# A two-layer transformer kernel: where the second half of a residual product is computed, and how the last mixture's output is laid out

### What does this kernel compute?

```python
x = _layernorm(x + _L0_attn_ref(x, ...))        # class token + local window attention, 16 heads of 8
x = _layernorm(x + _L0_xattn_ref(x, ctx, ...))  # causal self attention + cross attention
x = _layernorm(x + _L0_ffn_ref(x, ...))         # 16 experts, each picks its 64 tokens of rms-normed rows
x = _layernorm(x + _L1_attn_ref(x, ...))        # gated recurrence, then a gated MLP (512 hidden):
    # x = x + y
    # hid = _linear(rmsnorm(x), w_fc, b_fc) * silu(_linear(rmsnorm(x), w_fcact, b_fcact))
    # return x + _linear(hid, w_out, b_out)
x = _layernorm(x + _L1_xattn_ref(x, ctx, ...))  # cross attention
x = _layernorm(x + _L1_ffn_ref(x, ...))         # 8 experts, top 2 of each token, 192 hidden each:
    # y = einsum(silu(x @ W1) * (x @ W3), W2);  out = sum over experts of y * comb
```

### Which lines change?

- Routing: the rows' three bf16 terms of six tiles are formed by POOL at the end of slot `S_OPEN`, those of the last two tiles after the lists are gathered; fillers are put into two slots and ahead of the last transposes.
- Experts: `F_EXPERT` goes from 1 to 0, so no fillers stand ahead of each expert's matmuls.
- MLP: `product` of the first half stands ahead of unit 5, its sum and norm between the later `hidden` blocks. `product` of the second half is issued in slot 1 of the second pipeline, its sum in slot 4, and its norm is done by ACT (scale and bias) in slot 12 in place of DVE; the table load for the exponential moves behind the barrier. The transposes of that half move from slot 10 to slot 21. The pipeline's first fillers go from 16 to 8.
- Last mixture: the output is accumulated with tokens on the partitions (the hidden block is the stationary operand, four matmuls of 128 columns a block), the residual comes in through an identity matmul, and the closing copy, transposes and addition go. The second half is normed and stored in two pairs of tiles.

```diff
-F_EXPERT = 1
+F_EXPERT = 0
...
-S_NORMED, S_NEEDED = 10, 32 - PRE
+S_PRODUCT, S_SUMMED, S_POWER, S_NORM, S_NORMED, S_NEEDED = 1, 4, 6, 12, 21, 32 - PRE
+F_SECOND = 8
...
+S_WARM, F_LAST = {238: 5, 240: 1}, 14
...
-    attention_pipeline(nc, m, jobs, "l1_", max_banks=2, cleared=True, side=lambda ctx: [router, last_norm, top2], then=top2, dve_first=True)
+    attention_pipeline(nc, m, jobs, "l1_", max_banks=2, cleared=True, side=lambda ctx: [router, last_norm, top2], then=top2, fill=F_SECOND,
+                       dve_first=True)
...
+        pool.wait_ge(part.pv_done, 11 * BATCH)
+        pool.wait_ge(part.m1_read, part.m1_no["routed", 1] + 1)
+        row_terms(link, 0, TILES - QT).then_inc(xnl_ready, 1)
+        pool.wait_ge(xnl_ready, 1)
+
+    def row_terms(link, lo, hi):
+
+        g, rem = nc.gpsimd, m.x[1][:, lo:hi, :]
+        link(g.tensor_tensor(xn[:, lo:hi], rem, row(m, "moe_norm").unsqueeze(1).broadcast_to([P, hi - lo, D]), ALU.mult))
+        link(g.tensor_copy(xnl[:, 0, lo:hi], xn[:, lo:hi]))
+        link(g.tensor_tensor(rem, xn[:, lo:hi], xnl[:, 0, lo:hi], ALU.subtract))
+        link(g.tensor_copy(xnl[:, 1, lo:hi], rem))
+        return g.tensor_tensor(xnl[:, 2, lo:hi], rem, xnl[:, 1, lo:hi], ALU.subtract)
...
         pool.wait_ge(part.xs_ready, BATCH)
-        pool.wait_ge(part.pv_done, 9 * BATCH)
-        link(g.tensor_tensor(xn, m.x[1][:, :, :], row(m, "moe_norm").unsqueeze(1).broadcast_to([P, TILES, D]), ALU.mult))
         pool.wait_ge(xnT_mm, 1)
-        link(g.tensor_copy(xnl[:, 0], xn))
-        link(g.tensor_tensor(m.x[1][:, :, :], xn, xnl[:, 0], ALU.subtract))
-        link(g.tensor_copy(xnl[:, 1], m.x[1][:, :, :]))
-        g.tensor_tensor(xnl[:, 2], m.x[1][:, :, :], xnl[:, 1], ALU.subtract).then_inc(xnl_ready, 1)
-        pool.wait_ge(xnl_ready, 1)
+        pool.wait_ge(gathered, 1)
+        row_terms(link, TILES - QT, TILES).then_inc(xnl_ready, 1)
+        pool.wait_ge(xnl_ready, 2)
...
+        if slot in S_WARM:
+            keep_warm(nc, m, B[0], S_WARM[slot])
...
     def tensor_on(pe):
         t = nc.tensor
+        keep_warm(nc, m, B[0], F_LAST)
         pe.wait_ge(part.xs_ready, BATCH)
         turned(B[3], TILES - QT, TILES, xnT_mm)
...
         link(v.tensor_copy(pooled[:, CAP:CAP + SEQ], logits[EARLY:EARLY + E0, :]))
+        v.sem_inc(gathered, 1)
         for i in range(CAP // 8):
...
-    hid = [a[:, 14336:16384].rearrange("p (f t) -> p f t", f=FT), a[:, 8192:10240].rearrange("p (f t) -> p f t", f=FT)]
+    hid = [a[:, 14336:16384].rearrange("p (f t) -> p f t", f=FT), a[:, 12288:14336].rearrange("p (f t) -> p f t", f=FT)]
...
-        def product(c):
-            pe.wait_ge(hid_in, FT * (c + 1))
+        def product_first():
+            pe.wait_ge(hid_in, FT)
             for i in range(4):
                 for f in range(FT):
-                    ins = t.matmul(B[c][:, i * D:(i + 1) * D], hid[c][:, f, i * P:(i + 1) * P],
+                    ins = t.matmul(B[0][:, i * D:(i + 1) * D], hid[0][:, f, i * P:(i + 1) * P],
                                    m.w_out[:, f, :], start=(f == 0), stop=(f == FT - 1))
             ins.then_inc(out_mm, 1)
 
...
         unit(4)
+        product_first()
         unit(5)
-        product(0)
         unit(6)
         unit(7)
-        product(1)
         pe.wait_ge(zf, 1)
         for i in range(4):
-            ins = t.transpose(B[2][:, i * P:(i + 1) * P], m.x[1][:, i, :], m.ident[:, :])
+            ins = t.transpose(B[0][:, i * P:(i + 1) * P], m.x[1][:, i, :], m.ident[:, :])
         ins.then_inc(xt_mm, 1)
...
-        act.wait_ge(neg, 3)
-        s.activation(table[:, :], ndt[:, :], ACT.Exp).then_inc(neg, 1)
         act.wait_ge(xt_mm, 1)
-        s.copy(m.xT[1][:, cols(0)], B[2][:, :]).then_inc(xt_in, 1)
...
-        def norm_first():
+        def spread_first():
             dve.wait_ge(out_mm, 1)
             link(v.tensor_tensor(xr[:, tiles(0), :], xr[:, tiles(0), :], by_tile(B[0][:, :]), ALU.add))
...
@@ -1853,6 +1867,8 @@
                 ins = v.bn_aggr(m.mv[:, i, :], m.stats[:, i, :])
             link(ins)
             v.tensor_scalar(m.veps[:, tiles(0)], m.mv[:, tiles(0), 1], LN_EPS, None, ALU.add).then_inc(var_ready, 1)
+
+        def norm_first():
             dve.wait_ge(rstd_ready, 1)
             for i in range(4):
...
-        for u in range(1, 2 * FT):
+        for u in range(1, FT + 1):
             hidden(u)
+        spread_first()
+        hidden(FT + 1)
         norm_first()
+        for u in range(FT + 2, 2 * FT):
+            hidden(u)
...
-        if slot == 1:
+        if slot == S_POWER:
             pool.wait_ge(self.var_ready, 1)
             self.nc.gpsimd.tensor_tensor(m.rstd[:, 4:TILES], m.veps[:, 4:TILES], m.eps[:, 0:1].broadcast_to([P, 4]),
-                                         ALU.pow).then_inc(self.rstd_ready, 1)
+                                                                                      ALU.pow).then_inc(self.rstd_ready, 1)
             pool.wait_ge(self.rstd_ready, 1)
+            shift = m.rms[:, 4:TILES]
+            self.nc.gpsimd.tensor_tensor(shift, m.mv[:, 4:TILES, 0], m.rstd[:, 4:TILES], ALU.mult).then_inc(self.rstd_ready, 1)
+            pool.wait_ge(self.rstd_ready, 2)
+            self.nc.gpsimd.tensor_scalar(shift, shift, -1.0, None, ALU.mult).then_inc(self.rstd_ready, 1)
+            pool.wait_ge(self.rstd_ready, 3)
         if slot == S_NEEDED:
             pool.wait_ge(self.z_ready, 1)
 
     def tensor(self, pe, slot):
         m = self.m
+        if slot == S_PRODUCT:
+            for i in range(4):
+                for f in range(FT):
+                    ins = self.nc.tensor.matmul(m.bank[1][:, i * D:(i + 1) * D], self.hid[:, f, i * P:(i + 1) * P],
+                                                m.w_out[:, f, :], start=(f == 0), stop=(f == FT - 1))
+            ins.then_inc(self.out_mm, 1)
+        if slot == S_MAX:
+            pe.wait_ge(self.var_ready, 1)
...
+        if slot == S_SUMMED:
+            self.nc.scalar.activation(self.table[:, :], m.eps[:, 0:1], ACT.Exp).then_inc(self.exp_in, 1)
+        if slot == S_NORM:
+            act.wait_ge(self.rstd_ready, 3)
+            for i in range(4, TILES):
+                ins = self.nc.scalar.activation(m.x[1][:, i, :], m.x[2][:, i, :], ACT.Identity, bias=m.rms[:, i:i + 1],
+                                                scale=m.rstd[:, i:i + 1])
+            ins.then_inc(self.z_ready, 1)
...
-        if slot == 0:
+        if slot == S_SUMMED:
+            dve.wait_ge(self.out_mm, 1)
             link(v.tensor_tensor(xr[:, second, :], xr[:, second, :], m.bank[1][:, :].rearrange("p (t d) -> p t d", d=D), ALU.add))
...
-        if slot == S_SPLIT + 1:
-            dve.wait_ge(self.rstd_ready, 1)
-            for i in range(4, TILES):
-                link(v.tensor_scalar(m.x[1][:, i, :], xr[:, i, :], m.mv[:, i, 0:1], m.rstd[:, i:i + 1], ALU.subtract, ALU.mult))
-            v.sem_inc(self.z_ready, 1)
...
-        self.outT = a[:, 18432:19456]
-        self.acc = (B[4], B[5])
+        self.acc = ([B[4]] * 4, [B[5], B[5], B[6], B[6]])
...
     def project(self, pe, u):
+        t, m = self.nc.tensor, self.m
         c, f = divmod(u, HT)
         pe.wait_ge(self.hid_in, u + 1)
-        self.nc.tensor.matmul(self.acc[c][:, :], self.w2[:, f, :], self.hid[u % 2], start=(f == 0), stop=(f == HT - 1)).then_inc(self.o_mm, 1)
-
-    def untranspose(self, pe, c):
-        pe.wait_ge(self.oT_in, c + 1)
-        for i in range(4):
-            ins = self.nc.tensor.transpose(self.acc[c][:, i * P:(i + 1) * P], self.outT[:, 512 * c + i * P:512 * c + (i + 1) * P],
-                                           self.m.ident[:, :])
-        ins.then_inc(self.ot_mm, 1)
+        if f == 0:
+            pe.wait_ge(self.x1_ready, 2 * c + 2)
+            for i in range(4 * c, 4 * c + 4):
+                t.matmul(self.out_rows(i), m.ident[:, :], m.x[2][:, i, :],
+                         start=(i == 4 * c or self.out_bank(i) is not self.out_bank(i - 1)), stop=False, skip_group_check=True)
+        for i in range(4 * c, 4 * c + 4):
+            ins = t.matmul(self.out_rows(i), self.hid[u % 2][:, (i % 4) * P:(i % 4 + 1) * P], self.w2[:, f, :],
+                           start=False, stop=(f == HT - 1), skip_group_check=True)
+            if f == HT - 1 and i % 4 == 1:
+                ins.then_inc(self.pair_mm, 1)
+        ins.then_inc(self.o_mm, 1)
...
-    def out_copy(self, act, c):
-        act.wait_ge(self.o_mm, HT * (c + 1))
-        self.nc.scalar.copy(self.outT[:, 512 * c:512 * c + 512], self.acc[c][:, :]).then_inc(self.oT_in, 1)
...
-            if u == HT + 3:
-                self.untranspose(pe, 0)
         self.project(pe, 2 * HT - 2)
         self.project(pe, 2 * HT - 1)
-        self.untranspose(pe, 1)
 
...
-        def norm_half(c):
-            dve.wait_ge(self.ot_mm, c + 1)
-            ts = slice(4 * c, 4 * c + 4)
```

(116 more changed lines are left out.)

### What did one profiled run look like?

The page is one execution under the profiler, slowest core; times in us unless marked ns, Lnnn a source line. Parts: engine busy times, 40 slices in busy tenths (PEclk is TensorE's granted clock), DMA queues, the critical chain, the costliest instruction groups (busy, mean ns, idle before and its releaser), DMA issues. The chain is left out here.

```text
span 575.5 us, 10505 instructions
## 1 busy us (share of the span) xinstructions
PE 480.7 (84%) x3778; PEld 235.1 (41%) x3824; DVE 376.9 (66%) x923; ACT 223.1 (39%) x451; POOL 191.9 (33%) x326
## 2 busy tenths in 40 slices
PE   3899899988988879885369998697799888999993
PEld 2435344433433334332126985255323333444441
DVE  7545675776768668648995455844478885376574
ACT  1312345444664755663002113232214666624220
POOL 7641637466338363260600007600432200000000
PEclk9989899988999999998589998889599999999997
DMA  7221202144443210005212040000211100260700
GB/s 238 64 59 45 58 2 65 48 135 130 135 121 97 56 32 26 3 2 197 96 48 102 2 166 1 1 1 0 72 50 53 50 2 3 61 160 1 220 18 19
DMA packets 27091, 38.03 MB, mean 66 GB/s; under 512 B 3792, under 2 KB 19728, under 8 KB 26656
## 3 DMA queue, kind: packets, MB, share of 16 engines
q1 hardware_dynamic: 27040, 37.36, 21.6%
HBM read 23.91 MB, written 0.59 MB: 43 GB/s over the span
## 5 line engine op out<-in xcount | busy, mean ns | idle before, releaser
L1096 DVE TENSOR_REDUCE nmax<-bank 128x2 f32<-128x512 f32 (+2 forms) x240 | 144.6, 624 | 85.6 <-PE bank L865 39.9
L977 ACT ACTIVATE arena<-bank 128x512 f32<-128x512 f32 (+2 forms) x256 | 131.0, 526 | 124.4 <-PE bank L869 85.9
L865 PE MATMUL bank<-arena 62*128 62x256 bf16 (+2 forms) x512 | 86.9, 259 | 11.9 <-DVE nmax L1096 6.6
L507 PE MATMUL bank<-causal_qk,identb 128*128 128x512 bf16 x233 | 74.4, 417 | 17.3 <-DVEq L1480 7.2
L869 PE MATMUL bank<-arena 64*128 64x256 bf16 (+2 forms) x512 | 86.2, 257 | 2.2 <-ACT arena L977 1.5
L910 PE MATMUL bank<-arena 128*32 128x256 f32 (+4 forms) x1088 | 73.1, 348 | 9.4 <-ACT arena L977 3.1
L865 PEld LDWEIGHTS bank<-arena 62*128 62x128 bf16 x512 | 29.9, 94 | 79.9 <-issue 49.9
L507 PEld LDWEIGHTS bank<-causal_qk,identb 128*128 128x128 bf16 x275 | 24.3, 106 | 47.9 <-issue 13.7
L732 POOL TENSOR_SCALAR_AFFINE_SELECT arena<-arena 128x256 f32<-128x256 f32 x64 | 25.6, 409 | 50.2 <-ACT arena L977 49.4
L869 PEld LDWEIGHTS bank<-arena 64*128 64x128 bf16 x512 | 30.3, 94 | 16.7 <-issue 7.0
L691 POOL TENSOR_TENSOR arena<-qk,arena 128x512 bf16<-128x512 f32 x15 | 17.3, 1156 | 57.0 <-ACT arena L939 57.0
(11 more groups left out here) (316 smaller groups left out, 832.2 us busy)
## 6 DMA issues: line engine op xcount, KB each, us to landing
arena<-arena SPq DMA_DIRECT2D x96, 128.0 KB, 2.4
fcw<-in_fc1T SPq DMA_DIRECT2D x16, 256.0 KB, 3.5
arena<-in_fc2T SPq DMA_DIRECT2D x1, 4096.0 KB, 12.7
arena<-comb_rows SPq DMA_DIRECT2D x16, 256.0 KB, 4.6
fcw<-in_last SPq DMA_DIRECT2D x1, 2304.0 KB, 8.0
arena<-pos_rows SPq DMA_DIRECT2D x16, 128.0 KB, 3.0
arena<-comb_rows SPq DMA_DIRECT2D x16, 128.0 KB, 4.5
w<-in_w SPq DMA_DIRECT2D x1, 1216.0 KB, 5.9
```

Of the source, the lines that this page charges most:

```text
L507: nc.tensor.matmul(bank[:, :], m.identb[:, :], m.causal_qk[:, 0:4, :], start=True, stop=True)
L865: mins = t.matmul(mout[:, i, :], stack_rows(m, nm, h0 + i, 0, MAX_ROWS)[:, qt * P:(qt + 1) * P], stack_rows(m, nm, h0 + i, 1, MAX_ROWS)[:, ...
L977: s.activation(m.prob[h % 8][:, 0:w], score_bank(n, h)[:, 0:w], ACT.Exp).then_inc(exps, 1)
L1096: v.tensor_reduce(m.nmax[n % 2][:, qt, h0:h0 + nh], MX[c % NMX][:, 0:nh * (k1 - k0)].rearrange("p (h k) -> p h k", h=nh), AX.X, ALU.max, n ...
```

### What were the times without the change?

| | |
|---|---|
| median of 3 runs | 572.17 us (571.77 to 574.89) |
| profiled execution | 577.35 us, span 575.5 us |
| mean granted TensorE clock | 0.938 of full |
| PE, PEld busy | 480.7 us (84%), 235.1 us (41%) |
| DVE, ACT, POOL busy | 376.9 us (66%), 223.1 us (39%), 191.9 us (33%) |
| chain that ended last, by engine | PE 20%, DVE 5%, DMA 2%, ACT 1% |

### Faster or slower?

The kernel now needs 3.1% less time.

The changed kernel takes 553.94 us (median of 4 runs, 552.32 to 560.55), the kernel before 572.06 us (4 runs, one more than in the table above). The ratio is 0.969 with a 95% interval of 0.9645 to 0.9739: 18.1 us less, faster. The profiled execution of the changed kernel took 552.32 us, its span 550.3 us, at a mean granted clock of 0.974.

What follows compares the result with a forecast made beforehand. Four places, each bound by something else, such as DVE in routing and PE in the experts: 2 + 1 + 3 + 6 + 5.5 + 1 = 18.5 us, less 1.5 us for waits, gave 555.2 us, range 549 to 563 us.

Steps and rivals of the forecast that it cites:

- Routing, predicted 3 us: Routing's DVE chain: norm of two tiles 2 us less with POOL's rows done earlier, the copy behind it 1 us less.
- Experts, predicted 3 us: PE-bound experts: 17 fillers removed at 0.2 us of the path each, less what covers waits for DVE: 3 us.
- End of the MLP, predicted 6 us: Join: first half's sum and norm between hidden blocks, so the stage ends soon after the last block, near 395.3: 6 us.
- Start of the second pipeline, predicted 5.5 us: Barrier to first score maximum: moved product adds 3.8 us to PE; 8 fillers, transposes, DVE norm leave: 5.5 us less.
- Last mixture, predicted 1 us net: Last mixture: eight-pass projections and identity matmuls cost PE time; copy, transposes, addition gone and pairs overlapped save 3 us.
- 1.5 us taken off for waits behind the removed ones: Whole kernel: 1.5 us deducted from the 18.5 us sum for waits that show up behind the removed ones.
- The way to a slower kernel: Experts at half PE clock, each projection 0.4 us more than counted: near 578 us; slower by over 0.5% given 0.03.

### Why was the prediction right, and where single terms were off?

The prediction was 555.2 us in a range of 549 to 563 us; 553.94 us was measured, against 572.06 us before. The main cause is the join of the MLP with the second attention pipeline: with all of it put back, and everything else kept as changed, the kernel took 565.50 us, so 11.6 of the 18.1 us are the join's (11.3 of 17.5 us where the rows of the traces are compared stretch by stretch). That the time came within 1.3 us of the forecast is in part luck: the changed kernel's own four runs lie 8.2 us apart. Step by step:

- **Routing, predicted 3 us by keeping POOL's passes off DVE: right.** From the last context transposes to the count matmul the trace shows 25.80 us before and 23.04 us after. With only the row terms formed as before, and the new fillers kept, it was 25.91 us: DVE's norm of two tiles took 2.64 us beside POOL's multiply, and 0.60 us without it, and ended 0.08 us behind it. The whole kernel took 558.20 us then, in one run. The Trainium skill, page "SBUF — State Buffer", section "SBUF: two separate sides", says that some DVE operations and GpSimd share a port pair, which the first to start holds for its whole instruction. The traces agree: DVE's copy of 256 columns took 1.42 us and ended just behind POOL's subtraction, and took 0.28 us with POOL idle.

- **Experts, predicted 3 us for the 17 fillers at 0.2 us each less what covers waits: wrong in size, 1.5 us.** The stretch went from 27.93 to 26.41 us, and back to 27.93 us with the fillers alone put back. The step that failed is the price of a filler, put at 0.2 us. A pair of experts with its two fillers took 2.21 us for its 16 narrow passes and 1.93 us without, so a filler costs 0.14 us: the first weight load behind it runs beside it, and the second pass then follows the first after 0.06 us in place of 0.16 us. And at the end PE met a wait for ACT's activation that grew from 0.69 to 1.25 us. With the fillers alone put back the kernel took 556.78 us.

- **End of the MLP, predicted 6 us: right, by the reason given.** With the first half's sum and norm between the hidden blocks and the second product out of the way, the stretch from the second half's transposes to the barrier went from 22.89 to 16.65 us, 6.24 us. With the second product alone ahead of the barrier again the stretch was 20.56 us, so 3.9 us are its place and 2.3 us the first half's norm. This split holds only with that norm already moved. In the kernel before the second product ran beside DVE's sum and norm of the first half, not ahead of them: DVE began its sum at 394.36 us, PE the product at 394.50, and PE was done first and waited 1.43 us for DVE:

```profile
398.16 1.49 DVE L1858 TENSOR_SCALAR x<-x,mv,rstd 128x128 f32<-128x128 f32 x4 [1.19 <-POOL rstd L1661]
399.76 0.66 PE L1755 MATMUL bank<-ident,x 128*128 128x128 f32 x4 [1.43 <-DVEq L1859]
```

  By these rows the product moved alone would have gained nothing in this stretch, as DVE's work would still have ended at the same time. No run has it alone, so this is read and not shown.

- **Start of the second pipeline, predicted 5.5 us: the size was right (5.55 us), the reason in part.** The prediction counted the moved product as 3.8 us more of PE's work there. It costs nothing, as PE waits for DVE anyway. The wait that ends last is DVE's. In the kernel before that chain went (start us, us, what):

```profile
407.23 0.69 DVE arena L999
408.21 0.36 DVE x L1939
...
409.47 0.63 DVE arena L1020 x4
410.14 1.11 PE bank L1913 x4
411.48 5.39 PE bank L507 x15
```

  In the chain of waits of the changed kernel behind the barrier DVE splits queries and keys, then sums and measures the late half, and PE's fillers start only then:

```profile
387.90 0.69 DVE arena L1001
388.59 0.61 DVE x L1973
...
390.54 0.39 DVE mv L1977 x4
...
390.95 0.18 DVE veps L1979
391.13 0.05 issue
391.18 1.90 PE bank L509 x8
```

  The 5.55 us are three parts. The fillers start 8.07 us behind the barrier, not 10.13 us (2.06 us). Half of this is the split of queries and keys, after which DVE goes on 5.48 us behind the barrier and not 6.49 us (388.59 - 383.11 and 407.84 - 401.35). The granted clock up to there was 1.00 and not 0.54, and PE's second pair of matmuls took 0.64 us of the chain and not 1.16 us; DVE's first copy, which no longer runs beside a pass of POOL, took 0.20 us and not 0.74 us. The other half is what follows it: DVE's late norm and PE's transposes no longer stand there, but 2.5 us of the late half's sum and statistics do. Nothing but the whole join was put back for these, so how they share the 2.06 us is read from the rows and not shown by a run. The 16 fillers took 5.32 us before and 3.56 us in the run with 16 fillers (1.76 us, by the clock). And there are only 8 of them, 1.83 us (1.73 us). The granted clock over the stretch rose from 0.56 to 1.00, which the prediction had not counted. It is the product in slot 1 that keeps it up: with the product alone moved back PE idled 4.92 us, the clock was 0.50 behind that, the fillers took 3.12 us, and the whole kernel 560.69 us. The Trainium skill, page "TensorE: Matmul & The Clock Gate", section "What's actually happening", says that the clock is gated by how busy PE has been, with full and half rate as its states; the trace agrees, 1.00 ahead of the idle time and 0.50 behind it.

- **Given back, not foreseen: 0.5 us.** The late half's transposes now stand among the score maxima of the first job. That stretch of the second pipeline went from 83.70 to 84.19 us, and was 83.69 us with the join put back.

- **Last mixture, predicted 1 us net (2 us more on PE, 3 us less at the end): right in kind, 1.9 us in size.** The units took 66.34 us in place of 64.81 us (1.5 us more): a projection in eight passes takes 0.89 us from start to start in place of 0.86 us, and the identity matmuls 0.89 us a half. Behind the last projection 6.76 us are left of 10.19 us (3.4 us less). With the mixture alone put back the traces gave 1.8 us and the medians 3.7 us.

- **1.5 us taken off for waits behind the removed ones: not needed.** Half a microsecond of it showed, and the terms that were too small, 0.9 us in the last mixture and 0.2 us in the MLP, made up for most of the 1.5 us too much for the experts.

The way to a slower kernel, half the clock through the experts and 0.4 us more for each projection, did not come: the granted clock was 1.00 in both kernels from the first expert matmul to the recurrence, and a projection costs 0.03 us more.

What stays open: the first transposes of the recurrence to those of the second half took 24.37 us in the changed kernel's profile and 26.80 to 28.09 us in the seven others, though its code is the same in all eight. The granted clock was 0.93 there and 0.82 in the kernel before, and no part of the change was seen to set it. The changed kernel's runs also spread more (552.32 to 560.55 us) at mean clocks of 0.975 to 0.951. And its median may be somewhat low: if what the stretches show for the part put back is taken off each experiment's time, 554.2 to 555.9 us are left in the six of them, and 553.94 us was measured.

### What carries over to other kernels?

Where a stage waits for another engine, move matmuls that are needed anyway into that wait: they are hidden, and they keep the clock up for what follows, which was worth 1.3 us on top of 3.9 us here. Look at both sides of such a wait first: before the change the same product was already hidden beside DVE's work, and it counted only once that work was gone. Price a filler by the start of the matmul behind it, with and without it, not by its own duration. And compare two kernels by stretches between marks whose code is the same, since the clock alone moved unchanged stretches by almost 4 us.

### What did the runs show of the hardware that was not expected?

A wide bfloat16 matmul ahead of narrow float32 passes costs less than its own time: two of them added 0.28 us to a pair of experts though each stood over 0.2 us ahead of the first pass, because the first weight load runs beside it. Behind that the passes of 64 columns start 0.112 us apart with or without it. And DVE's searches for the eight largest values are not held up by POOL: they took 0.35 us beside POOL's passes over all rows, where a plain copy was stretched from 0.28 to 1.42 us.
